# Three transformer layers on one core: the order of a step's work changed on all engines

### What is the reference?

```python
mod = jax.nn.silu(c) @ w_ada + b_ada
shift_msa, scale_msa, gate_msa, shift_mlp, scale_mlp, gate_mlp = jnp.split(mod, 6, axis=1)
h = _ln(x) * (1.0 + scale_msa[:, None, :]) + shift_msa[:, None, :]
qkv = (h @ w_qkv).reshape(B, N, 3, HEADS, hd)
...
attn = jax.nn.softmax(jnp.einsum('bhqd,bhkd->bhqk', q, k) * scale, axis=-1)
o = jnp.einsum('bhqk,bhkd->bhqd', attn, v).transpose(0, 2, 1, 3).reshape(B, N, D)
o = o @ w_proj + b_proj
x = x + gate_msa[:, None, :] * o
h2 = _ln(x) * (1.0 + scale_mlp[:, None, :]) + shift_mlp[:, None, :]
m = jax.nn.gelu(h2 @ w_fc1 + b_fc1, approximate=False) @ w_fc2 + b_fc2
return x + gate_mlp[:, None, :] * m
```

### Which lines change?

PE computes the first two score units of step t+1, and ACT their exponentials, beside the last fc2 of step t; the write-back of fc2 by ACT (now through the buffer `gl`, not `h3`) comes after them. A step on PE then starts with the projection and the transposes of ln1, and the transposes of the write-back come two score units later. The modulation of ln1 goes from ACT to DVE. The two halves of the row maxima are closed inside the same step, and the maxima pass begins two units earlier, ahead of the output transposes; DVE does its attention output after the first two maxima, and the normalisation for the next pair one tile at a time between maxima. USES assigns the banks anew. The weight loads at a change of layer are staged half in `oe`, since `prob` already holds exponentials (`staged`), the modulation vector m3 is split in two, and the loads of the maxima rows move accordingly; of these parts only `staged` is shown.

```diff
-USES = ([("ln1_0", 2, "F"), ("xb0", 0, "X"), ("xb1", 1, "X"), ("ln1_1", 2, "F"), ("proj0", 0, "B"), ("proj1", 1, "B"),
-         ("mr1", 2, "M"), ("xa0", 0, "B"), ("xa1", 1, "B"), ("qk0", 2, "F"), ("qk1", 0, "F"), ("qk2", 1, "F"),
-         ("qk3", 2, "F"), ("v0", 0, "F"), ("ln2_0", 1, "B"), ("ln2_1", 2, "B"), ("otm0", 0, "O"), ("otm1", 1, "O"),
-         ("v1", 2, "F"), ("fc1_0", 2, "B"), ("otm2", 0, "O"), ("otm3", 1, "O"), ("ofm0", 0, "O"), ("ofm1", 1, "O")]
-        + [(f"fc1_{j}", 2, "B") for j in range(1, J)] + [("fc2_0", 0, "B"), ("fc2_1", 1, "B"), ("mr0", 2, "N")])
+USES = ([("proj0", 2, "B"), ("ln1_0", 0, "F"), ("proj1", 1, "B"), ("ln1_1", 0, "F"), ("xb0", 2, "X"), ("xb1", 0, "X"),
+         ("qk0", 1, "F"), ("xa0", 2, "B"), ("xa1", 0, "B"), ("qk1", 1, "F"), ("qk2", 2, "F"), ("v0", 0, "F"), ("qk3", 1, "F"),
+         ("ln2_0", 2, "B"), ("ln2_1", 0, "B"), ("otm0", 1, "O"), ("otm1", 1, "O"), ("v1", 2, "F"), ("otm2", 1, "O"),
+         ("otm3", 0, "O"), ("fc1_0", 2, "B"), ("ofm0", 1, "O"), ("ofm1", 0, "O")]
+        + [(f"fc1_{j}", 2, "B") for j in range(1, 6)] + [("fc2_0", 0, "B"), ("fc2_1", 1, "B"), ("mr0", 2, "N")]
+        + [(f"fc1_{j}", 2, "B") for j in range(6, J)] + [("mr1", 2, "N")])
...
-        MR_AFTER = MAXES * (J - 1)
+        MR_AT = 4
+        MR_AFTER = MAXES * (MR_AT + 2)
+        RESTS = (4, 6, 8, 10)
+        def staged(k):
+            return prob[:, GH + k % RING] if k % RING < GH else oe[:, (k % RING - GH) // 2, 2 * (k % 2):2 * (k % 2) + 2]
         def schedule(eng, prelude_, body, back, switch0, switch3):
...
                 some(UNITS - MR_AFTER)
+                for u in range(PER):
+                    exp_scores(0, u)
+                max_rows(PRE, 0, 1)
                 switch3(0)
...
             def body(t, kind, front, back, far):
+                slots = {}
+                def at(k, f, *args):
+                    slots.setdefault(k, []).append(lambda: f(kind, *args))
+                if back:
+                    at(0, project, t - 1, 0)
+                    at(1, project, t - 1, 1)
                 if front:
-                    ln1(kind, t + 1, 0)
+                    at(0, ln1, t + 1, 0)
+                    at(1, ln1, t + 1, 1)
                 if far:
-                    x_out_back(kind, t - 2)
-                slots = {}
-                def at(u, f, *args):
-                    slots.setdefault(u // GH, []).append(lambda: f(kind, *args))
-                if front:
-                    at(2, ln1, t + 1, 1)
-                if back:
-                    for oc in range(C):
-                        at(3 + oc, project, t - 1, oc)
-                at(5, max_rows, t, 1)
+                    at(2, x_out_back, t - 2)
                 if back:
                     for i in range(2):
-                        at(7 + i, x_mid_back, t - 1, i)
+                        at(3, x_mid_back, t - 1, i)
                 if front:
                     for i in range(2 * C):
-                        for c in range(C):
-                            at(9 + 3 * i + c, qk, t + 1, i, (c,))
+                        at(2 + i, qk, t + 1, i)
                     for i in range(BT):
-                        at(19 + 2 * i, values, t + 1, 0, (i,))
+                        at(4 + i, values, t + 1, 0, (i,))
                 if back:
                     for c in range(C):
-                        at(23 + c, ln2, t - 1, c)
+                        at(6, ln2, t - 1, c)
                 for i in range(BT):
-                    at(27 + i, o_tokens, t, i)
-                for u in range(UNITS):
-                    exp_scores(t, u)
-                    if u % PER < PER - 1:
-                        continue
-                    if u > PER:
-                        attend(t, u // PER - 1)
-                    for f in slots.get(u // PER, []):
+                    at(6 + i, o_tokens, t, i)
+                if front:
+                    at(7, values, t + 1, 1)
+                for k in range(2 * G):
+                    if k:
+                        for u in range(PER * k, PER * (k + 1)):
+                            exp_scores(t, u)
+                        attend(t, k - 1)
+                    for f in slots.get(k, []):
                         f()
+                attend(t, 2 * G - 1)
+                some = maxes(t + 1)
                 if front:
-                    values(kind, t + 1, 1)
-                attend(t, 2 * G - 1)
+                    some(MAXES)
+                for i in range(BT, TILES):
+                    o_tokens(kind, t, i)
                 if back:
                     fc1(kind, t - 1, 0)
-                for i in range(BT, TILES):
-                    o_tokens(kind, t, i)
                 o_features(kind, t, 0)
                 o_features(kind, t, 1)
-                some = maxes(t + 1)
+                def next_begins():
+                    for u in range(PER):
+                        exp_scores(t + 1, u)
                 if back:
                     def extra(j, k):
-                        if front:
-                            if k == 0:
+                        if front and k == 0:
+                            if j < J - 1:
                                 some(MAXES)
-                            if j == J - 2 and k == 1:
+                            else:
+                                next_begins()
+                            if j == MR_AT:
                                 max_rows(kind, t + 1, 0)
+                        if front and k == 1 and j == J - 1:
+                            max_rows(kind, t + 1, 1)
                     mlp(kind, t - 1, extra)
                 elif front:
-                    some(MR_AFTER)
+                    some(MR_AFTER - MAXES)
                     max_rows(kind, t + 1, 0)
                     some(UNITS - MR_AFTER)
+                    next_begins()
+                    max_rows(kind, t + 1, 1)
...
-            def front_normalise(n):
-                normalise(xres[:, n % PAIRS], 0, n, rstd0, xh, xh0_ready)
+            def front_normalise(n, i):
+                if i == 0:
+                    dve.wait_ge(rstd0, n + 1)
+                v.tensor_scalar(xh[:, i], xres[:, n % PAIRS, i], mv[:, 0, i, 0:1], rstd[:, 0, i:i + 1],
+                                ALU.subtract, ALU.mult).then_inc(xh0_ready, 1)
             def load_m0(n):
                 v.tensor_copy(m0[:], mod_p0[:, n]).then_inc(m0_ready, 1)
-            def load_m3(n):
-                v.tensor_copy(m3[:], mod_p3[:, n]).then_inc(m3_ready, 1)
+            def load_m3a(n):
+                v.tensor_copy(m3a[:], mod_p3[:, n, :, :, 0:4]).then_inc(m3a_ready, 1)
+            def load_m3b(n):
+                v.tensor_copy(m3b[:], mod_p3[:, n, :, :, 4:6]).then_inc(m3b_ready, 1)
+            def ln1(kind, n, c):
+                if c == 0:
+                    dve.wait_ge(m0_ready, n + 1)
+                    if not isinstance(n, int) or n > 0:
+                        dve.wait_ge(h0_split, C * n)
+                    if not isinstance(n, int) or n > 1:
+                        dve.wait_ge(o_split, C * (n - 1))
+                src, done = kind.full(dve, f"ln1_{c}")
+                for b in range(2):
+                    t = slice(b * N, (b + 1) * N)
+                    last = v.tensor_scalar(h0[:, c, t], src[:, t], m0[:, b, c, 0:1], m0[:, b, c, 1:2], ALU.mult, ALU.add)
+                last.then_inc(done, 1)
...
-            def maxima(kind, n):
+            def maxima(kind, n, t=None):
                 for u in range(UNITS):
-                    if u == HP:
-                        front_normalise(n + 1)
+                    if u in RESTS:
+                        front_normalise(n + 1, RESTS.index(u))
                     row_max(n, u // HP, u % HP)
                     if u % HP == HP - 1:
                         max_parts(n, u // HP)
+                    if u == 1 and t is not None:
+                        o_out(kind, t)
                     if u == MR_AFTER - 1:
                         max_rows(kind, n, 0)
+                max_rows(kind, n, 1)
...
             def body(t, kind, front, back, far):
                 if front:
                     load_m0(t + 1)
+                if back:
+                    load_m3a(t - 1)
+                if front:
+                    for c in range(C):
+                        ln1(kind, t + 1, c)
+                    round_h0(kind, t + 1)
                 if far:
                     for i in range(2):
                         add_x(kind, f"xb{i}", t - 2, i)
                 if back:
-                    load_m3(t - 1)
+                    load_m3b(t - 1)
                 if front:
-                    round_h0(kind, t + 1)
-                max_rows(kind, t, 1)
+                    qk(kind, t + 1, 0)
                 if back:
                     for i in range(2):
                         add_x(kind, f"xa{i}", t - 1, i)
                     norm_stats(xres[:, (t - 1) % PAIRS], 1, t - 1, st3)
                 if front:
```

(140 more changed lines are left out.)

### Where does the old version spend its time?

The page is one execution under the profiler, slowest core; times in us unless marked ns, Lnnn a source line. Parts: engine busy times, 40 slices in busy tenths (PEclk is TensorE's granted clock), DMA queues, the critical chain, the costliest instruction groups (busy, mean ns, idle before and its releaser), DMA issues.

```text
span 2255.6 us, 39753 instructions
## 1 busy us (share of the span) xinstructions
PE 1885.0 (84%) x13144; PEld 1382.3 (61%) x13144; DVE 1423.5 (63%) x2684; ACT 1087.1 (48%) x1688; POOL 823.1 (36%) x750
## 2 busy tenths in 40 slices
PE   7767777367898999979788989898997999899986
PEld 6656666245666666656566666665665666666654
DVE  6888898457566665656656656555656565665621
ACT  2445543023546555455356554554454545555463
POOL 2556455412343333423233333332432343333422
PEclk7888987667999999989899999999998999999998
DMA  4100100434345324541543234532453244423410
GB/s 140 61 25 27 49 16 1 82 50 54 45 59 58 41 26 49 57 66 24 83 58 45 29 42 57 58 42 32 58 57 68 34 57 57 51 29 37 57 58 19
DMA packets 100512, 110.29 MB, mean 49 GB/s; under 512 B 13488, under 2 KB 91232, under 8 KB 100192
## 3 DMA queue, kind: packets, MB, share of 16 engines
q1 hardware_dynamic: 100448, 109.45, 33.5%
HBM read 28.09 MB, written 4.24 MB: 14 GB/s over the span
## 4 chain that ended last, share of the span: by engine, by line
PE 61%; issue 7%; DVE 6%; ACT 5%; DMA 1%; POOL 1%; SPq 1%; ACTq 0%; DVEq 0%; POOLq 0%
PE t_lin L97 13%; PE t_lin L98 11%; PE t_lin L99 11%; PE t_avb L1106 9%; PE t_scb L1095 5%; PE t_scb L1074 5%; ACT t_prob L1579 3%; DVE t_mx L1372 3%; PE t_lin L1033 2%; PE t_lin L1024 2%; PE t_lin L1116 1%; ACT t_h L1517 1%; PE t_lin L1125 1%; DMA t_prob<-in_tw 1%; DVE t_vaug L1365 1%
## 5 line engine op out<-in xcount | busy, mean ns | idle before, releaser
L1372 DVE TENSOR_REDUCE t_mx<-t_scb 128x4 f32<-128x1024 f32 x384 | 450.6, 1217 | 133.2 <-PE t_scb L1074 133.2
L1579 ACT ACTIVATE t_prob<-t_scb 128x1024 f32<-128x1024 f32 x384 | 376.2, 1029 | 135.8 <-PE t_scb L1095 134.8
L1606 POOL TENSOR_TENSOR t_g_lo<-t_gl,t_g_hi 128x512 fp32r<-128x512 f32 x192 | 246.8, 1286 | 533.0 <-ACT t_gl L1550 530.7
L1606 POOL TENSOR_TENSOR t_h_lo<-t_h,t_h_hi 128x512 fp32r<-128x512 f32 x144 | 184.7, 1295 | 458.6 <-DVE t_h_hi L1326 378.3
L1549 ACT ACTIVATE t_g_hi<-t_lin,t_bias 128x512 fp32r<-128x512 f32 x192 | 132.0, 687 | 430.9 <-PE t_lin L99 430.9
L1517 ACT ACTIVATE t_h<-t_lin,t_m 128x256 f32<-128x256 f32 x384 | 193.6, 566 | 282.8 <-PE t_lin L1024 112.5
L97 PE MATMUL t_lin<-t_h_hi,t_w_hi 128*128 128x512 f32 x576 | 241.7, 420 | 28.2 <-DVE t_vaug L1365 19.6
L98 PE MATMUL t_lin<-t_h_lo,t_w_hi 128*128 128x512 f32 x576 | 229.1, 398 | 0.0
L99 PE MATMUL t_lin<-t_h_hi,t_w_lo 128*128 128x512 f32 x576 | 227.9, 396 | 0.0
L1106 PE MATMUL t_avb<-t_prob,t_vaug 128*32 128x256 f32 x3072 | 213.4, 397 | 0.4 <-ACT t_oe L1557 0.4
L1095 PE MATMUL t_scb<-t_qp,t_kp 51*128 51x256 f32 x1536 | 158.8, 317 | 62.2 <-ACT t_prob L1579 59.3
(11 more groups left out here) (169 smaller groups left out, 3662.5 us busy)
## 6 DMA issues: line engine op xcount, KB each, us to landing
t_qp<-t_qk_hi SPq DMA_DIRECT2D x192, 128.0 KB
t_kp<-t_qk_hi SPq DMA_DIRECT2D x192, 128.0 KB
t_qp<-t_qk_lo SPq DMA_DIRECT2D x96, 128.0 KB
t_kp<-t_qk_lo SPq DMA_DIRECT2D x96, 128.0 KB
t_prob<-in_tw SPq DMA_DIRECT2D x36, 256.0 KB, 4.4
g_adj<-in_adj SPq DMA_DIRECT2D x8, 880.0 KB, 4.6
xres<-in_x SPq DMA_DIRECT2D x8, 512.0 KB, 5.1
out_x<-xres SPq DMA_DIRECT2D x8, 512.0 KB, 3.3
```

Source lines behind the costliest of these rows:

```text
L1372: v.tensor_reduce(mx[:, b, :, p], scb[u % SC][:].rearrange("p s (i k) -> p s i k", i=BT), AX_X, ALU.max).then_inc(mx_free, 1)
L1579: a.activation(prob[:, r:r + SIDES], scb[u % SC][:], ACT.Exp).then_inc(exped, 1)
L1606: g.tensor_tensor(lo, src, hi.bitcast(F32), ALU.subtract).then_inc(done, 1)
```

### What were the times without the change?

| quantity | value |
|---|---|
| time, median of 3 runs | 2261.31 us (2254.68 to 2301.5) |
| the profiled execution: its own time | 2257.45 us |
| the profiled execution: its span | 2255.6 us |
| PE busy | 1885.0 us (84%) |
| DVE busy | 1423.5 us (63%) |
| ACT busy | 1087.1 us (48%) |
| POOL busy | 823.1 us (36%) |
| chain that ended last: share by engine | PE 61%, issue 7%, DVE 6%, ACT 5% |

### What was expected?

PE's matmul list plus its idle places waiting for ACT was taken to bound the step (69.66 us, 63.65 busy); 4.4 us net per step over some 22 steps, 97 us, gave 2164 us, range 2115 to 2225.

### Faster or slower?

Change in run time: +3.4%.

The changed kernel took 2334.76 us (median of 10 runs), the kernel before 2263.27 us: a ratio of 1.0336, 95% interval 1.0296 to 1.0375, so 3.4% slower where 4.3% faster was forecast.

The account below looks back on a forecast made before the run.

Parts of the forecast that it names:

- PE's waits for ACT: PE idle in the regular step, at most 6.0 us winnable; largest named wait, scores held by exponentials, 8.0 us over two and a half steps.
- 4.4 us per step: Net gain forecast for each of some 22 full steps, 97 us; graph layer and changes of layer unchanged.
- ln1 on DVE: Added modulation before q and k rounding, estimated 4 x 476 ns, mostly covered by score units, attention product and write-back transposes.
- behind the score units: PE idle of 3.3 us per step there, expected to fall by about 2.5 us as ACT no longer arrives late.
- the turn of the step: PE idle at step start (0.7 us) and end (1.0 us), expected to give back most of its 1.7 us.
- the modelled ends of matmuls: PE idle hidden by modelled matmul ends; some expected back at the step's turn, no size given.
- The rival named: Uncovered ln1 chain DVE-POOL-q/k and bank waits: 6 us new idle per step, about 2300 us; slower by over 2%: 0.05.

### Why was the prediction wrong?

The prediction was 2164 us, on the sum that PE's waits for ACT go and 4.4 us per step are won net over 22 steps; the time was 2334.76.

**The main cause.** The change takes away the slack between the loads (packs) that bring the rounded q and k and their rests to the maxima pass and the pass that reads them. PE stands idle 4.7 us per step for those loads (112.2 us over 24 waits, before 12.5 us over 2), and behind the idle stretch the granted clock averaged 0.67 for 8.63 us, which costs 2.0 to 2.5 us more per step. With the first two units of the maxima pass put back behind the transposes of the attention output and the first part of fc1 (and DVE's attention output back ahead of the maxima), nothing else changed, the span fell from 2330.8 to 2237.5 us and the wait to 0.7 us per step. With POOL's subtraction for the first q part alone put ahead of the rstd power of the second norm, so that the first load left 5.6 us sooner, the span fell to 2243.4 us and the wait to 2.6 us. Both together gave 2234.6 us and one such wait in the whole execution: one cost, reached from two sides. Two orders that each look free spent the slack: PE reads the loads sooner, and DVE now rounds the first q part ahead of the statistics of the second norm, while POOL's program still wants the power made from these statistics before it takes up that q part.

**The step that failed.** The sum was called net, but only ln1 on DVE was set against the gain; the two maxima units that move ahead of the output transposes were not asked what they read and when it lands, so the wait for the loads stood at nothing. The kernel before held a warning: its first pack left at 1219.79 us, its maxima began at 1242.84, 23.05 us later. The new order left 11.65 us, and the loads took 16.2 us from the first issue to use (19.3 us where POOL's edit let the first pack go ahead of the others). The missing term is 4.3 us per step of added wait (99.7 / 23) and 2.0 to 2.5 us of slow clock, more than the 4.4 us expected.

**The gain failed too.** The waits that the change was made for are gone, as forecast: for exponentials (59.3 us in all), at the write-back (24.1 + 20.6 us) and for the v copy (19.6 us), 123.6 us or 5.4 us for each of the 23 steps that have a successor. No run shows 4.4 us per step won by it. The two savings that the prediction named come to at most 4.2 us (2.5 behind the score units, 1.7 at the turn of the step); what was to come from the modelled ends of matmuls had no number. With the loads in time again, the step shown took 68.60 us, 1.06 below the 69.66 before. From the beginning of the first maxima pass to that of the last, 23 steps, the windows are (kernel before, changed kernel, changed kernel with both edits; stretch, length, busy us of PE, its weight loads, DVE, ACT and POOL, PE clock, DMA share, GB/s):

```profile
453.27:2115.86 1662.59, 1463.59 (x10586) 1035.76 (x10587) 1020.65 (x1913) 842.66 (x1285) 554.36 (x440) 0.95 0.40 50
451.84:2186.06 1734.22, 1467.74 (x10559) 1048.56 (x10560) 1095.88 (x2023) 789.94 (x1191) 553.22 (x439) 0.93 0.39 47
450.30:2092.85 1642.55, 1440.53 (x10581) 1023.19 (x10581) 1061.17 (x2024) 791.64 (x1193) 555.35 (x439) 0.95 0.37 50
```

PE is idle for 199.0, 266.5 and 202.0 us of them. With both edits PE thus waits as long as before: the waits taken from ACT came back at DVE (70.0 us for the row maxima, before 25.6) and POOL (44.3 us for the rest of h, before 6.7) and at bank 2 (20.3 us). The 20.0 us that this kernel wins lie in PE's busy time.

**The clock was missing.** The prediction priced an idle microsecond at a microsecond. With 18 matmuls thrown into the idle stretch, whose results nobody reads, a step fell from 73.85 to 71.34 us at a clock of 1.00, although PE did 4.42 us more work and still stood waiting for the load at the end. Two pairs of 512-column matmuls in the changed kernel, at either level of the clock:

```profile
1276.91 0.63 PE L97 MATMUL t_lin<-t_h_hi,t_w_hi 128*128 128x512 f32 x1
1277.33 0.63 PE L98 MATMUL t_lin<-t_h_lo,t_w_hi 128*128 128x512 f32 x1
...
1282.35 0.39 PE L98 MATMUL t_lin<-t_g_lo,t_w_hi 128*128 128x512 f32 x1
1282.58 0.40 PE L99 MATMUL t_lin<-t_g_hi,t_w_lo 128*128 128x512 f32 x1
```

At the slow level one starts 0.42 to 0.43 us after the other, at the fast one 0.23, so these are 1.2 and 2.4 GHz. The Trainium skill, page "TensorE: Matmul & The Clock Gate", section "Wait — 56ns, not 53.3ns?", gives 426.7 and 215.7 ns for 512 columns at the two levels; the trace agrees with the first and is some 15 ns above the second.

**The rival named was real, but not the main one.** The prediction's other side was an ln1 chain through DVE and POOL that is not covered, with waits at the new banks, and a time of about 2300 us. The chain did show: 44.3 us of waits, before 6.7, where "most of it" was to be covered; with ln1 put back on ACT alone the span fell by 31 us to 2299.3, and the wait for the loads stayed at 112.3 us. The banks cost less: 20.3 us where the transpose of the first row maxima shares bank 2 with fc1, and 12.2 us at the second part of fc1. That the time came out past this rival's figure is not its doing: it did not name the loads.

**The account.** The windows above give 72.3 us per step before and 75.4 after, 3.1 us more, and 71.6 of the 75.2 us by which the span grew; 67.5 of them are idle time of PE. Busy time grew by 4.2 us only, since the new order saves busy time too (23.1 us with both edits), which hides most of the slow clock. The step of 69.66 us, to which 73.85 was compared, is one of the shorter ones of the kernel before: from one maxima pass to the next most of its steps take 71.2 us, at a mean clock of 0.98. It too loses some time to the clock. The graph layer has no part in the difference: the first maxima pass begins at 453.27 us before and at 451.84 after.

**What stays open.** With the slack restored the change is 0.65% faster than the kernel before (ratio 0.9935, 0.9887 to 0.9983), not 4.3%. How much could be had with ln1 on ACT as well was not settled, with one execution of 2223.45 us. That restored kernel begins its maxima later than the changed one, which may itself make part of the 70.0 us of waits for the row maxima; an order that keeps the early maxima with the loads in time was not tried, nor was DVE's old order of the norm's statistics and the first q part.

### What carries over to other kernels?

When an operation is moved earlier, list everything that it reads with the time at which each piece lands, and compare it with the new start; the old distance between a load's issue and its reader is a budget that a reorder can spend without any sign in the busy shares. The Trainium skill, page "DMA: Bandwidth & Descriptors", section "Rules for kernel authors", asks to issue a DMA early and wait on its semaphore late; here the wait came 11.65 us after the issue of loads that needed 16.2. When the order of two operations changes on one engine, change it on the engine that takes their results as well: an operation of 1.2 us that waited for its input stood ahead of the first load's producer, and the load left 5.6 us later for it. And a wait that goes is not yet time won: 123.6 us of waits for ACT went, and with the loads in time PE was idle for as long as before.

### What did the runs show of the hardware?

Work that is thrown away made the kernel faster: 18 matmuls (4.42 us) in an idle stretch of 4.53 us kept the granted clock at 1.00, where it had averaged 0.67 over the next 8.63 us, and the step lost 2.5 us (2.0 us on the mean of 23 steps). The loads from one SBUF layout to another moved 123 GB/s at a DMA share of 1.16 in the 13.2 us from 1268.18 us on. The issue of the last load for the first maxima (1266.70 us) was not the end of them (1272.71 us).
